# A graph-attention edge pass with its comparison rows in other memories, one step in another order

**Profiler page.** One profiled execution on the slowest core, in us unless ns is written; L12 is line 12 of the kernel. 1 busy time (PEld: TensorE's weight loads), 2 busy tenths in 40 slices (PEclk: granted clock), 3 DMA queues, 4 the chain that ended last, 5 costly groups with the idle time before them and its releaser, 6 DMA issues. The chain is left out here.

```text
span 2216.4 us, 34830 instructions
## 1 busy us (share of the span) xinstructions
PE 1574.3 (71%) x8862; PEld 1023.6 (46%) x8901; DVE 1355.7 (61%) x2693; ACT 1030.3 (46%) x2370; POOL 1092.6 (49%) x1178
## 2 busy tenths in 40 slices
PE   6366666666666666666635299859999772999966
PEld 5122222222222222222214288737999762888855
DVE  7799999999999999999967211164100263211115
ACT  3667667767776776776614144233000021222323
POOL 1577777777777777777705523312111036122221
PEclk9698999999999999999965599969999875999988
DMA  7456666656666666666632377552999322666744
GB/s 227 117 159 169 167 167 169 175 162 169 174 166 168 170 174 164 168 176 163 167 97 78 109 222 233 167 199 76 271 278 280 99 63 100 209 216 212 219 145 129
DMA packets 275019, 375.25 MB, mean 169 GB/s; under 512 B 64697, under 2 KB 213491, under 8 KB 274792
## 3 DMA queue, kind: packets, MB, share of 16 engines
q1 hardware_dynamic: 211648, 203.72, 31.7%
q0 software_dynamic: 50208, 141.48, 23.7%
q10 hardware_dynamic: 13078, 29.08, 3.8%
HBM read 247.01 MB, written 127.55 MB: 169 GB/s over the span
## 5 line engine op out<-in xcount | busy, mean ns | idle before, releaser
L548 POOL DMA_INDIRECT f_buf<-ftab,scol x806 | 791.9, 982 | 279.0 <-issue 245.0
L886 DVE TENSOR_TENSOR f_cell_hot<-ps,hots 128x1800 bf16<-128x1800 f32 x155 | 313.7, 2027 | 3.3 <-issue 3.3
L662 PE MATMUL ps<-f_cell_hot,f_src_hot 128*128 128x450 bf16 x816 | 185.0, 359 | 141.6 <-DVE f_cell_hot L886 137.3
L771 ACT ACTIVATE f_rows_to<-iota,f_now_row 128x128 bf16<-128x128 f32 x816 | 249.2, 388 | 9.4 <-issue 9.3
L688 PE MATMUL ps<-f_buf,f_hot_e 128*32 128x272 f32 x1632 | 175.8, 512 | 83.7 <-DVE f_buf L935 82.2
L935 DVE TENSOR_TENSOR f_buf<-f_buf,ps 128x1024 f32<-128x1024 f32 x204 | 234.8, 1212 | 0.3 <-ACT ps L744 0.3
L662 PEld LDWEIGHTS ps<-f_cell_hot,f_src_hot 128*128 128x128 bf16 x816 | 72.5, 99 | 267.2 <-DVE f_cell_hot L886 108.2
L1761 POOL DMA_INDIRECT ys<-y_y,y_to x68 | 66.4, 977 | 202.1 <-DVE y_y L1850 191.7
L1094 PE MATMUL ps<-g_loaded,nb_parts 128*128 128x216 f16 x1500 | 139.6, 256 | 0.0
L1094 PEld LDWEIGHTS ps<-g_loaded,nb_parts 128*128 128x128 bf16 x1500 | 138.8, 98 | 0.0
L1072 DVE TENSOR_TENSOR accT<-accT,ps 128x36 f32 x124 | 23.9, 193 | 181.9 <-PE ps L1094 126.7
(11 more groups left out here) (436 smaller groups left out, 2973.4 us busy)
## 6 DMA issues: line engine op xcount, KB each, us to landing
y_wts<-in_L_ffn_w_dram SPq DMA_DIRECT2D x68, 512.0 KB, 4.0
xs<-zero_rows SPq DMA_DIRECT2D x33, 1032.0 KB, 21.2
counts<-f_stage SPq DMA_DIRECT2D x51, 450.0 KB, 3.5
x_wts<-in_L_ffn_expert_w_dram SPq DMA_DIRECT2D x84, 256.0 KB, 3.5
xs<-zero_rows SPq DMA_DIRECT2D x51, 403.1 KB
g_loaded<-counts ACTq DMA_DIRECT2D x10, 1350.0 KB, 13.7
f_buf<-ftab,scol POOLq DMA_INDIRECT x806
y_xr<-xs SPq DMA_DIRECT2D x34, 258.0 KB, 3.8
```

Of the source, the lines that this page charges most:

```text
L548: nc.gpsimd.indirect_dma_start(out=buf[u][:, j, :], out_offset=None, in_=s.ftab, in_offset=bass.IndirectOffsetOnAxis(ap=s.scol[:, b * CB + ...
L662: last = nc.tensor.matmul(cells[k % 2], src_hot[:, j, :], cell_hot[:, j, :], start=j % GC == 0, stop=j % GC == GC - 1)
L771: nc.scalar.activation(rows_to[:, j, :], s.iota[:], ACT.Abs, bias=now_row[b.side][:, half * n + j:half * n + j + 1])
L886: nc.vector.tensor_tensor(cell_hot[:, k * UC:(k + 1) * UC, :], bc(numbers, 1, UC), bc(now, 2, CELLS), ALU.is_equal).then_inc(last_ready if ...
```

**Timings so far.**

- median of 3 executions: 2214.74 us
- the profiled execution, its own time: 2218.17 us
- its span, first to last instruction: 2216.4 us
- busy DVE / PE / POOL / ACT over the span: 61% / 71% / 49% / 46%
- edge pass, from the first gather to the last merge: 63.2 to 1139.5 us

**Task.**

```python
ft = (feat @ W).reshape(n, 8, 32)
a1, a2 = einsum(ft, attn_l), einsum(ft, attn_r)      # one number per node and head
e  = leaky_relu(a1[src] + a2[dst], 0.2)
m  = segment_max(e, dst)                             # per destination and head
ex = exp(e - m[dst])
s  = segment_sum(ex, dst)
out = segment_sum(ft[src] * (ex / s[dst])[:, :, None], dst)
```

**Patch.** It does these things, all in `stage_flash`:

1. `cell_hots` becomes 4 instructions of 450 elements in place of one of 1800. They read `half_numbers`, the same numbers as float16, two to a word, in PSUM; the cell of the edge is a pointer scalar in SBUF. `numbers` keeps 128 columns.
2. `mask_chunks` writes a row `nrow` first (128 elements, is crow unlike the first node), drains, and forms `not_near` from `numbers` in PSUM and `nrow` in SBUF, with a pointer scalar `window` that no longer moves. `first_node` and `own_window` go.
3. `mx` lies in PSUM bank 7 in place of SBUF, so `own_tops` has one input in SBUF and one in PSUM.
4. `arguments` ends with the subtraction; ScalarE does the clamp in `weigh`: a Relu of minus z, a drain, and the two Exp with scale -1.
5. In the last but one step (there is a next batch, and none after it) TensorE looks up, spreads, masks and folds, then sums up and places, and brings last; VectorE does the arguments and half of the messages before `chunk_tops`; ScalarE keeps the sums before it fades.
6. `slot_tops` moves from bank 6 to bank 5.

```diff
--- before.py
+++ after.py
@@ -491,10 +491,10 @@
         blocks = [o[:, :, 0:W8] for o in hot_e]
         flat_e = [o[:].rearrange("p j c -> p (j c)") for o in hot_e]
         crow, bmask = two("crow", [128, 128]), two("bmask", [128, W8, CB], BF16)
-        not_near, own_window = sb("not_near", [128, W8, 128], BF16), sb("own_window", [128, W8], F32)
+        nrow, window, not_near = sb("nrow", [128, 128], BF16), sb("window", [128, 1], F32), sb("not_near", [128, W8, 128], BF16)
         chunk_mask = sb("chunk_mask", [128, CB, HEADS], BF16)
         left = two("left", [128, CB, HEADS])
-        mx, own_tops = two("mx", [128, W8]), sb("own_tops", [128, W8, 128], F32)
+        own_tops = sb("own_tops", [128, W8, 128], F32)
         ones = sb("ones", [128, 128], F32)
         src_hot, cell_hot, rows_to = sb("src_hot", [128, CB, 128], BF16), sb("cell_hot", [128, CB, CELLS], BF16), sb("rows_to", [128, CB // 2, 128], BF16)
         now_row, now_cell = two("now_row", [128, CB]), two("now_cell", [128, UC])
@@ -504,12 +504,12 @@
         spots = two("spots", [128, CB, 2 * HEADS])
         tops = two("tops", [W128, 5, HEADS])
         bm, zz, gap = two("bm", [W128, HEADS]), two("zz", [W128, 2, HEADS]), two("gap", [W128, HEADS])
-        z, arg = two("z", [128, CB, HEADS]), two("arg", [128, CB, HEADS])
+        z, arg, below = two("z", [128, CB, HEADS]), two("arg", [128, CB, HEADS]), sb("below", [128, CB, HEADS], F32)
         st, part = two("st", [W128, RW]), sb("part", [128, RW], F32)
         of_chunk, chunk = sb("of_chunk", [128, CB], F32), sb("chunk", [128, 1], F32)
         srow = sb("srow", [128, NC], I32)
         fc, drel, crel = sb("fc", [128, NC], F32), sb("drel", [128, NC], F32), sb("crel", [128, NC], F32)
-        bfirst, slot, first_node = [sb(n, [128, NBT], F32) for n in ("bfirst", "slot", "first_node")]
+        bfirst, slot = [sb(n, [128, NBT], F32) for n in ("bfirst", "slot")]
         base = sb("base", [1, NBT], I32)
         turn_at, lap_at, over = [sb(n, [128, 1], F32) for n in ("turn_at", "lap_at", "over")]
         gathered = [sem(f"gathered{u}") for u in range(BUF)]
@@ -526,9 +526,11 @@
         wide2 = wide
         cells = [ps[0:TP, 2 + z, 0:CELLS] for z in range(2)]
         look = ps[:, 4, 0:2 * HEADS * CB].rearrange("p (j a h) -> p j a h", j=CB, a=2)
-        slot_tops = ps[:, 6, 384:384 + 2 * HEADS]
+        slot_tops = ps[:, 5, 384:384 + 2 * HEADS]
         acc, total = ps[:, 5, 0:RW], ps[:, 6, 0:RW]
-        numbers, cfirstw = ps[:, 7, 0:CELLS], ps[:, 7, CELLS:CELLS + NBT]
+        numbers, cfirstw = ps[:, 7, 0:W128], ps[:, 7, CELLS:CELLS + NBT]
+        mx = ps[:, 7, CELLS + NBT:CELLS + NBT + W8]
+        half_numbers = ps[:, 7, W128:W128 + CELLS // 2].bitcast(F16)
         ex = ps[:, 4, 384:384 + CB * HEADS].rearrange("p (j h) -> p j h", h=HEADS)
         fo = [f[:] for f in two("fo", [W128, HEADS])]
         QJ = CB // 4
@@ -707,6 +709,15 @@
                 bring(b0)
 
                 def step(b, nxt, after, later):
+                    if nxt and not after:
+                        look_up(b)
+                        spread_chunks(nxt)
+                        mask_spread(nxt)
+                        fold_chunks(nxt)
+                        sum_up(b)
+                        place_sums(b)
+                        bring(nxt)
+                        return
                     if nxt:
                         spread_chunks(nxt)
                     look_up(b)
@@ -741,8 +752,10 @@
 
             def weigh(b):
                 act.wait_ge(arg_ready, b.count())
-                nc.scalar.activation(ex, arg[b.side][:], ACT.Exp).then_inc(ex_ready, 1)
-                nc.scalar.activation(heads[b.slot][:, :, :, HD], arg[b.side][:], ACT.Exp).then_inc(ex_kept, 1)
+                nc.scalar.activation(below[:], z[b.side][:], ACT.Relu, scale=-1.0)
+                act.drain()
+                nc.scalar.activation(ex, below[:], ACT.Exp, scale=-1.0).then_inc(ex_ready, 1)
+                nc.scalar.activation(heads[b.slot][:, :, :, HD], below[:], ACT.Exp, scale=-1.0).then_inc(ex_kept, 1)
 
             def keep_sums(b):
                 act.wait_ge(summed, b.count())
@@ -822,6 +835,10 @@
                     if after:
                         lay(after, 2)
                         lay(after, 3)
+                    if nxt and not after:
+                        keep_sums(b)
+                        fade(nxt)
+                        return
                     if nxt:
                         fade(nxt)
                     keep_sums(b)
@@ -847,7 +864,6 @@
                 nc.vector.tensor_scalar(fc[:], s.cmin[:], turn_at[:], -1.0, ALU.add, ALU.add)
                 nc.vector.tensor_scalar(bfirst[:], s.bmin[:], lap_at[:], None, ALU.add)
                 nc.vector.tensor_scalar(cfirstw, s.f0[:, 0:NBT], turn_at[:], None, ALU.add)
-                nc.vector.tensor_scalar(first_node[:], s.f0[:, 0:NBT], turn_at[:], None, ALU.add)
                 dve.drain()
                 nc.vector.tensor_scalar(base[:], bfirst[0:1, :], float(N), None, ALU.min)
                 nc.vector.scalar_tensor_tensor(out=slot[:], in0=cfirstw, scalar=1.0, in1=bfirst[:], op0=ALU.add, op1=ALU.subtract)
@@ -876,14 +892,18 @@
                 dve.wait_ge(fo_ready, b.count(1))
                 first = column(cfirstw, b).broadcast_to([128, 128])
                 nc.vector.tensor_tensor(hot_w[b.side][:], crow[b.side][:], first, ALU.is_equal)
-                nc.vector.scalar_tensor_tensor(out=not_near[:], in0=bc(crow[b.side][:], 1, W8), scalar=column(first_node, b), in1=bc(own_window[:], 2, 128),
-                                               op0=ALU.not_equal, op1=ALU.mult).then_inc(near_ready, 1)
+                nc.vector.tensor_tensor(nrow[:], crow[b.side][:], first, ALU.not_equal)
+                dve.drain()
+                nc.vector.scalar_tensor_tensor(out=not_near[:], in0=bc(numbers[:, 0:W8], 2, 128), scalar=window[:], in1=bc(nrow[:], 1, W8),
+                                               op0=ALU.is_equal, op1=ALU.mult).then_inc(near_ready, 1)
 
             def cell_hots(b, k):
                 dve.wait_ge(built, b.quarter(k - UNITS))
                 at = b.i * CB + k * UC
-                now = s.hots[:, 0, at:at + UC] if isinstance(at, int) else s.hots[:, 0, bass.ds(at, UC)]
-                nc.vector.tensor_tensor(cell_hot[:, k * UC:(k + 1) * UC, :], bc(numbers, 1, UC), bc(now, 2, CELLS), ALU.is_equal).then_inc(last_ready if k == UNITS - 1 else hot_ready, 2 if k == UNITS - 2 else 1)
+                for j in range(UC):
+                    now = s.hots[:, 0, at + j:at + j + 1] if isinstance(at, int) else s.hots[:, 0, bass.ds(at + j, 1)]
+                    last = nc.vector.tensor_scalar(cell_hot[:, k * UC + j, :], half_numbers, now, None, ALU.is_equal)
+                last.then_inc(last_ready if k == UNITS - 1 else hot_ready, 2 if k == UNITS - 2 else 1)
 
             def mask_batch(b):
                 far, near = bc(columns(crel, b), 2, W8), bc(numbers[:, 0:W8], 1, CB)
@@ -895,9 +915,9 @@
 
             def chunk_tops(b):
                 dve.wait_ge(spread, b.count())
-                nc.vector.tensor_reduce(mx[b.side][:], wide, AX_X, ALU.max).then_inc(mx_ready, 1)
-                dve.drain()
-                nc.vector.tensor_tensor(own_tops[:], bc(s.ident[:], 1, W8), bc(mx[b.side][:], 2, 128), ALU.mult).then_inc(tops_laid, 1)
+                nc.vector.tensor_reduce(mx, wide, AX_X, ALU.max).then_inc(mx_ready, 1)
+                dve.drain()
+                nc.vector.tensor_tensor(own_tops[:], bc(s.ident[:], 1, W8), bc(mx, 2, 128), ALU.mult).then_inc(tops_laid, 1)
 
             def batch_tops(b):
                 t = tops[b.side]
@@ -924,13 +944,11 @@
                 dve.drain()
                 nc.vector.scalar_tensor_tensor(out=arg[b.side][:], in0=zb[:], scalar=0.2, in1=zb[:], op0=ALU.mult, op1=ALU.max)
                 dve.drain()
-                nc.vector.tensor_tensor(zb[:], arg[b.side][:], look[:, :, 1, :], ALU.subtract)
-                dve.drain()
-                nc.vector.tensor_scalar(arg[b.side][:], zb[:], 0.0, None, ALU.min).then_inc(arg_ready, 1)
-
-            def messages(b):
+                nc.vector.tensor_tensor(zb[:], arg[b.side][:], look[:, :, 1, :], ALU.subtract).then_inc(arg_ready, 1)
+
+            def messages(b, some=range(QJ)):
                 dve.wait_ge(ex_ready, b.count())
-                for r in range(QJ):
+                for r in some:
                     m = heads[b.slot][:, r:CB:QJ, :, 0:HD]
                     nc.vector.tensor_tensor(m, m, bc(ex[:, r:CB:QJ, :], 3, HD), ALU.mult).then_inc(msg_ready, 1)
 
@@ -958,10 +976,13 @@
                 dve.drain()
 
             nc.vector.memset(one[:], 1.0)
+            nc.vector.tensor_scalar(window[:], s.part[:, 1:2], 1.0, None, ALU.add)
             nc.vector.memset(ones[:], 1.0)
             cell_tables()
             dve.sem_inc(numbered, 1)
-            nc.vector.tensor_copy(numbers, s.table[:])
```

(14 more changed lines are left out.)

**Effect.** New time over old: 0.9892, so faster.

The changed kernel takes 2191.21 us (median of 4, 2188.19 to 2192.15), the one before 2214.78: a ratio of 0.9892, 95% interval 0.9875 to 0.9909. The forecast was 2187.6, in a range of 2181 to 2204. The profiled execution took 2192.15 us, its span is 2190.4.

A forecast was written before the change was run, and what follows sets the result against it. Gathers and VectorE ran level; after the change the gathers would be the only bound. Way in 2.6, long gathers 20, way out 4.5: 27.1 us off 2218.17 gives 2191.1, less 3.43 to the median: 2187.6 us, range 2181 to 2204.

The forecast's parts named there:

- What bounds: In the pass, POOL's gathers run without pause at 20.02 us a batch plus long ones; VectorE level at 19.86 us.
- Comparisons: cell_hots on VectorE: each split comparison costs 0.37 us, bounds 0.36 and 0.60, a gain of 1.4 us a step.
- the slower rival: VectorE's comparisons take one element at a time, 0.60 us each; 2265 us; chance 0.09.
- Long gathers: POOL gathers held beside not_near and own_tops become short: 20 us gained (0 to 23.1), 3 us left to other instructions.
- The second rival: Long gathers stay, held by other VectorE instructions in fixed phase with POOL: 2200 to 2207.6 us; chance 0.13.
- The way in: Before POOL starts batch 2, six shorter comparison passes on VectorE's path, less nrow: 2.6 us gained (0 to 4).
- The way out: After the last copy_left, the new order of step 49 starts spread_tops(50) earlier: 4.5 us gained (0 to 6).
- VectorE's step: VectorE's own time a step falls from 19.86 to 18.5 us, 1.5 us under the gathers' 20.02.
- The clamp: L929 leaves VectorE, 0.3 us a step; ScalarE's Relu costs nothing under cover, 0.45 us a step without it.
- the third rival: ScalarE takes over: the Relu's 0.45 us comes on the path each step, 22 us, about 2209 us; chance 0.04.
- From execution to median: Whole kernel: the median of runs lies 3.43 us under the profiled execution, taking 2191.1 to 2187.6 us.

The follow-up runs named there:

- experiments 4 and 5: Changed kernel with one product back to two SBUF inputs: bucket tops (mx) in SBUF, 2210.39 us; or the old mask not_near, 2207.74 us.
- experiment 9: Changed kernel with the old order of the last but one step on all three engines, slot_tops staying in bank 5: 2192.69 us, ratio 0.9898.
- experiment 3: Kernel before with only the split comparisons and the clamp moved to ScalarE (parts 1 and 4): 2228.05 us, ratio 1.0067.
- experiment 7: Changed kernel with a batch's 16 cells first copied to a fixed tile, from which the comparisons take their scalar: 2189.31 us, ratio 0.9881.
- Experiment 2: Kernel before with only the mask and the tops read from PSUM (parts 2 and 3): 2213.72 us, ratio 0.9995.

**Why the prediction was right.**

- **What bounds** held: gathers at 1.251 us each and VectorE level with them. Parts 2 and 3 alone gave nothing, parts 1 and 4 alone a loss, the whole 23.6 us.
- **Comparisons**: taken at 0.37 us, bounds 0.36 and 0.60; they cost 0.36. Two elements at a time, so the slower rival is out. The Trainium skill, "VectorE: DVE Perf Modes", has up to two for such an operand (section "The perf-mode tier table"), and the trace agrees. The prediction's estimate of 359 ns, worked out from the 120 cycles that the Trainium skill has there for a PSUM source (the section on the TRN2 errata), counts a whole new instruction with its 450 elements, and the 0.36 us from start to start agree with it.
- **Long gathers**, 20 us: the chain became 20.6 us shorter, with 2.4 us left for the 3 that I left to others. The second rival, gathers held in a fixed phase by what remains, is out in its size but not in what holds them: the few held ones stand beside L959 (`merge`, 0.42 us) and L945 (0.29 us), at most 0.23 us each (1.18 us for 0.947). The phase was another matter than I took it for: it was fixed before, cheaply, and in experiments 4 and 5 it was not, at some 24 us each. I had given the two products no worth of their own; either alone undoes most of the gain.
- **The way in**, 2.6 us: 2.8.
- **The way out**, 4.5 us: 3.2 from `copy_left` in the profiled execution, which had a granted clock of 0.70 there, and 6.4 in the second one, which had 0.86. The step was right in direction (experiment 9); its size is not settled.
- **VectorE's step**, 18.5 us, "1.5 us under the gathers": the step that failed. The step itself takes 18.33, but the loop's edge adds 3.0 us to every fourth, which no row of before showed (3.3 us there in all, now 36.5), and the wait for sums stays (29.9 us in 31 waits). So `copy_left` waits for a gather in 18 of 51 steps, where I had it wait in most. With the clamp back, 20.16 us were measured. So the margin was not 1.5 us but less than the clamp and its drain cost, which I had at 0.3, and a forecast with a small edit more on VectorE would have been wrong by 13 us. That the total came out in spite of this is partly luck: what was left of the margin just sufficed.
- **The clamp** was taken as 0.3 us gained beneath a cover; in truth it decided whether VectorE stayed under the gathers. On ScalarE its Relu cost nothing seen: the third rival is out, since the changed kernel's gathers follow each other without a break.
- **From execution to median**: the sum gave 2191.1 for a profiled execution, which took 2192.15. The median was 0.9 us under that, not the 3.43 of before; this is most of the 3.6 us by which the forecast lay low.

**What to carry to other kernels.**

Where two engines run level, cost a change by both at once: half of it can be worth nothing or less, and the last 0.3 us of margin in a step can hold half of the gain. Do not price an instruction that can hold the other engine by what it cost in one trace: that depends on where the two meet, and an edit elsewhere can move the place. The same `not_near` held 48 gathers for 9.3 us before and 48 for 28.1 in experiment 3, and one product alone cost as much as both had. And when a chain of gathers has become the bound, look at its front: the wait ahead of the third batch was worth 7 us, in one line.

**What the runs showed that I had not expected.**

- The edge of VectorE's loop costs 3.0 us where it cost 0.3, once twelve comparisons a step take their addresses from registers (experiment 7). The queue of instructions moved 106 packets for 50, and with fixed addresses both went back. That code is loaded anew at the edge is my reading of the packets; the runs show that stall and packets come and go together.
- TensorE's granted clock fell from 0.94 (110 to 1100 us) to 0.86 (110 to 1075), and its L646 matmuls, the first behind `copy_left`, went from 642 to 884 ns each; that is hidden under the gathers. Faster steps alone are not the reason: in experiment 3 a step takes 20.8 us, more than before, and yet the clock is 0.81 (110 to 1110) and the same matmuls take 1035 ns over the whole execution, where the kernels before and after have 652 and 890. TensorE's idle time just ahead of them grows alongside (10.6, 24.8 and 63.5 us), but with the clamp back it is 7.1 us at 776 ns, so the cause stays open.
- In the kernel before no `copy_left` after the seventh waits, POOL waits for nobody, and yet the two engines keep step: steps of 20.49 us in the mean, the same gather under `not_near` in 43 batches on end. Free gathers would take 20.02 us a batch; the holds make up the 0.47 us between, so the 23 us of long gathers were what the gathers had to spare beside VectorE rather than a cost of their own. Experiment 2 bears that out (no holds, same time); that the holds are what kept the two in step is a reading of these rows and was not tested by itself.
